# A broadcast operand by way of a staging buffer and a copy inside SBUF, with the stores and the weight loads in another order

**Profile.** How to read it: one execution, slowest core, us unless ns; L and a number is a source line. 1 busy time by engine, 2 the same in 40 slices (tenths; PEclk the granted TensorE clock), 3 DMA queues, 4 the chain that set the end, 5 groups by cost and what they waited for, 6 DMA issues and landing times.

```text
span 371.5 us, 5453 instructions; the slowest of 8 cores (365.5 to 371.5 us)
## 1 busy us (share of the span) xinstructions
PE 326.4 (88%) x1884; PEld 295.0 (79%) x1884; DVE 231.2 (62%) x198; ACT 154.6 (42%) x266; POOL 275.8 (74%) x213
## 2 busy tenths in 40 slices
PE   0065754979799999999999999999999999999997
PEld 0044543868699999999999999999999999999985
DVE  0402624186586868686868686868686886868510
ACT  1200313235272727272726263636363635454313
POOL 2874551539689898989898989898989693939630
PEclk9996796899899999999999999999999999999999
DMA  7679699699999999999899999898989899800000
GB/s 202 192 125 210 95 198 183 128 229 234 230 199 224 190 226 184 235 204 227 170 219 176 218 187 220 176 218 178 222 172 222 177 225 198 189 1 2 1 2 0
DMA packets 36562, 63.99 MB, mean 172 GB/s; under 512 B 21771, under 2 KB 25580, under 8 KB 36406
## 3 DMA queue, kind: packets, MB, share of 16 engines
q1 hardware_dynamic: 33106, 59.49, 75.5%
q10 hardware_dynamic: 868, 3.48, 3.0%
q0 software_dynamic: 2560, 0.66, 2.4%
HBM read 62.58 MB, written 1.03 MB: 171 GB/s over the span
## 4 chain that ended last, share of the span: by engine, by line
PE 73%; DMA 14%; SPq 9%; issue 1%; POOL 1%; DVE 0%; ACT 0%
PE z L526 15%; PE z L516 11%; PE z_odd L526 9%; PE z L533 8%; PE z_even L526 8%; DMA x_rows<-emb 7%; PE z_odd L533 5%; PE z_even L533 4%; PE z L545 4%; DMA pair<-x_rows 4%; SPq L297 4%; PE z_odd L545 2%; PE z_even L545 2%; SPq L286 2%; SPq L289 2%; DMA ids_sb<-in_ids_dram 2%
## 5 line engine op out<-in xcount | busy, mean ns | idle before, releaser
L350 POOL TENSOR_TENSOR low<-prod,high 128x768 fp32r<-128x768 f32 (+1 forms) x128 | 197.0, 1559 | 59.5 <-ACT high L418 58.6
L418 ACT ACTIVATE high<-prod 128x768 fp32r<-128x768 f32 (+1 forms) x128 | 91.0, 735 | 94.1 <-DVE prod L477 89.0
L477 DVE TENSOR_TENSOR prod<-xh,xk 128x1280 f32<-128x1280 f32 x64 | 92.0, 1482 | 34.2 <-ACT xk L371 28.0
L334 POOL DMA_INDIRECT emb<-in_table_dram,rows_sb x80 | 78.2, 977 | 14.8 <-issue 11.6
L526 PE MATMUL z<-prod,w_whole 128*128 128x256 f32 x320 | 81.6, 386 | 8.4 <-ACT direct L371 5.8
L516 PE MATMUL z<-prod,w_sb 117*128 117x256 f32 (+1 forms) x224 | 59.6, 411 | 13.6 <-DVE prod L477 7.7
L526 PEld LDWEIGHTS z<-prod,w_whole 128*128 128x128 f32 x320 | 56.9, 193 | 14.8 <-ACT direct L371 6.0
L477 DVE TENSOR_TENSOR prod<-pair,x_ps 117x1024 f32<-117x1024 f32 (+1 forms) x32 | 34.2, 1084 | 53.3 <-DMA pair<-x_rows 26.8
L516 PEld LDWEIGHTS z<-prod,w_sb 117*128 117x128 f32 (+1 forms) x224 | 44.0, 207 | 20.1 <-issue 14.5
L477 DVE TENSOR_TENSOR prod<-xh,xk_odd 128x1280 f32<-128x1280 f32 x32 | 46.3, 1483 | 14.7 <-POOL low L350 7.4
L533 PE MATMUL z<-high,w_high 128*128 128x256 f32 x160 | 53.9, 362 | 1.1 <-ACT high L418 1.1
(11 more groups left out here) (63 smaller groups left out, 290.4 us busy)
## 6 DMA issues: line engine op xcount, KB each, us to landing
xh<-x_rows SPq DMA_DIRECT2D x128, 320.0 KB
pair<-x_rows SPq DMA_DIRECT2D x48, 273.0 KB
x_three<-x_rows SPq DMA_DIRECT2D x48, 39.0 KB
xh<-in_w_dram ACTq DMA_DIRECT2D x2, 640.0 KB, 9.8
w_whole<-in_w_dram ACTq DMA_DIRECT2D x1, 1280.0 KB
emb<-in_table_dram,rows_sb POOLq DMA_INDIRECT x80, 8.2
wt_sb<-in_W_top_dram SPq DMA_DIRECT2D x2, 512.0 KB
x_rows<-emb SPq DMA_DIRECT2D x16, 32.0 KB
```

The lines of the kernel that those rows point to most:

```text
L334: pool.indirect_dma_start(emb[:, at, :], None, table, bass.IndirectOffsetOnAxis(ap=rows_sb[:, at:at + 1], axis=0)).then_inc(s_gather[at // ...
L350: pool.tensor_tensor(low_sub(s), prod_sub(s), high_sub(s).bitcast(F32), ALU.subtract).then_inc(s_low, 1)
L418: act.activation(high_sub(s), prod_sub(s), ACT.Copy).then_inc(s_high, 1)
L477: dve.tensor_tensor(prod_tiles(n), one, other.unsqueeze(1).broadcast_to([rows, many, W]), ALU.mult).then_inc(s_prod, 1)
```

**Timings so far.**

| what | value |
|---|---|
| time, median of 3 runs | 374.46 us (372.4 to 374.47) |
| the profiled execution | 373.29 us, its span 371.5 us on the slowest core |
| busy in the span | PE 88%, PEld 79%, POOL 74%, DVE 62%, ACT 42% |
| chain that ended last | PE 73%, DMA 14%, SPq 9% |
| transfers | 63.99 MB, 172 GB/s over the span |
| xh loads | 128 of 320 KB |
| pair0 loads | 48 of 273 KB |

**Task.**

```python
e = jnp.stack([tbl_f[ids[:, f]] for f in range(39)], axis=1)        # [b, 39, 16]
x0 = xk = e
for idx, (W, b) in enumerate([(w0, b0), (w1, b1), (w2, b2)]):       # W: [39, fk, 128], fk = 39, 64, 64
    z = relu(jnp.einsum('bhd,bkd,hks->bsd', x0, xk, W) + b[None, :, None])
    if idx != 2:
        xk = z[:, :64, :]
        direct.append(z[:, 64:, :])
    else:
        direct.append(z)
logit = jnp.sum(jnp.concatenate(direct, axis=1), axis=-1)           # [b, 256]
h = jnp.concatenate([logit, dense_ctx], axis=1)
y = relu(relu(h @ W_top1 + b_top1) @ W_top2 + b_top2) @ W_top3
```

**Patch.** xh no longer comes from device memory to its 128 partitions. Each part is loaded to a staging buffer, flat, on every eighth partition (16 partitions, 5 KB on each), and one transfer inside SBUF spreads it from there, each of the 16 to 8 neighbours. flat has four places, and its loads run two parts ahead. The store of the next chunk is issued between the pair0 loads and the xh loads of a chunk, in the first chunks too. The indices of the first chunk come in a load of their own, and the loads of the weights of layers 1 and 2 wait on ScalarE's queue for the first store. h1, h2 and y_sb lie in pair0 from now on, which makes room for flat.

```diff
@@ -63,6 +63,10 @@
 AHEAD = 3
 SLOTS = AHEAD * PARTS
 LAG = 2
+
+EACH = 8
+FLATS = 4
+LEAD = 2
 
 STEP = P // RW
 LOOKUPS = -(-FIELDS // STEP)
@@ -156,6 +160,7 @@
         pair0 = sb("pair0", [P, 2, T0, W])
         x0_three = sb("x0_three", [P, 2, W])
         xh = sb("xh", [P, SLOTS, GT, W])
+        flat = sb("flat", [P, FLATS, GT * W])
         prod = sb("prod", [P, PRODS, GT, W])
         high = sb("high", [P, HIGHS, MAX_SPLIT, W], F32R)
         low = sb("low", [P, LOWS, MAX_SPLIT, W], F32R)
@@ -168,9 +173,10 @@
         wt1_sb = sb("wt1_sb", [P, 2, H1])
         wt1d_sb = sb("wt1d_sb", [D, H1])
         wt2_sb = sb("wt2_sb", [P, M1, H2])
-        h1 = sb("h1", [P, M1, ROWS])
-        h2 = sb("h2", [P, M2, ROWS])
-        y_sb = sb("y_sb", [1, ROWS])
+
+        h1 = pair0[:, 0, 0:M1, :]
+        h2 = pair0[:, 0, M1:M1 + M2, :]
+        y_sb = pair0[0:1, 1, 0, :]
 
         bias_sb = small_sb[:, 0:3]
         bt1_sb = small_sb[:, 3:3 + M1]
@@ -192,7 +198,7 @@
         h2_ps = [b[:, 0:ROWS] for b in xk2]
         y_ps = z0[0:1, ROWS:2 * ROWS]
 
-        s_ids = sem("ids_loaded")
+        s_ids = [sem(f"ids_loaded{i}") for i in range(2)]
         s_rows = sem("table_rows_ready")
         s_w0 = sem("w0_loaded")
         s_stage = [sem(f"w_stage_loaded{i}") for i in range(PIECES)]
@@ -207,6 +213,7 @@
         s_x0 = [sem(f"x0_stored{i}") for i in range(2)]
         s_three = [sem(f"x0_three_loaded{i}") for i in range(2)]
         s_pair0 = [sem(f"pair0_loaded{i}") for i in range(2)]
+        s_flat = [sem(f"flat_loaded{slot}") for slot in range(FLATS)]
         s_xh = [sem(f"xh_loaded{slot}") for slot in range(SLOTS)]
         s_x0ps = sem("x0_ps_ready")
         s_xk1 = sem("xk1_ready")
@@ -237,7 +244,7 @@
             return (c * PARTS + part) % SLOTS
 
         def xh_loads(c):
-            return 2 * 16 * (c // AHEAD + 1)
+            return 16 * (c // AHEAD + 1)
 
         def z_of(layer, c):
             return (z0, z1, z2[c % 2])[layer][:, 0:W]
@@ -261,7 +268,8 @@
 
         @block.sync
         def _(sp):
-            sp.dma_start(ids_sb[:], ids).then_inc(s_ids, 16)
+            for i, some in enumerate((slice(0, LOOKUPS), slice(LOOKUPS, N_LOOKUPS))):
+                sp.dma_start(ids_sb[:, :, some], ids[:, :, some]).then_inc(s_ids[i], 16)
 
             def store_x0(c):
 
@@ -290,29 +298,47 @@
                                  bass.AP(x0_rows, x0_at(c, j * T0), [[W, FIELDS], [1, T0 * W]])
                                  ).then_inc(s_pair0[c % 2], 16)
 
+            def load_flat(at):
+
+                if at >= CHUNKS * PARTS:
+                    return
+                c, part = at // PARTS, at % PARTS
+                if at >= FLATS:
+
+                    old, old_part = (at - FLATS) // PARTS, (at - FLATS) % PARTS
+                    sp.wait_ge(s_xh[xh_slot(old, old_part)], xh_loads(old))
+                if part == 0:
+                    wait_stored(c)
+                for lo, field in ((0, 2 * part), (HALF, 2 * part + 1)):
+                    sp.dma_start(flat[lo:lo + HALF:EACH, at % FLATS],
+                                 bass.AP(x0_rows, x0_at(c, field * GT), [[0, HALF // EACH], [1, GT * W]])
+                                 ).then_inc(s_flat[at % FLATS], 16)
+
             def load_xh(c, part):
 
+                at = c * PARTS + part
+                load_flat(at + LEAD)
+                sp.wait_ge(s_flat[at % FLATS], 16 * 2 * (at // FLATS + 1))
+                if c >= AHEAD:
+
+                    sp.wait_ge(s_prod, INDEX[Group(2, c - AHEAD, part)] + 1)
                 slot = xh_slot(c, part)
-                for lo, field in ((0, 2 * part), (HALF, 2 * part + 1)):
-                    sp.dma_start(xh[lo:lo + HALF, slot],
-                                 bass.AP(x0_rows, x0_at(c, field * GT), [[0, HALF], [1, GT * W]])
-                                 ).then_inc(s_xh[slot], 16)
+                sp.dma_start(xh[:, slot], bass.AP(flat, (at % FLATS) * GT * W,
+                                                  [[EACH * FLATS * GT * W, P // EACH], [0, EACH], [1, GT * W]])
+                             ).then_inc(s_xh[slot], 16)
 
             store_x0(0)
-            load_pair0(0)
-            for part in range(PARTS):
-                load_xh(0, part)
-            store_x0(1)
-            load_pair0(1)
-            for part in range(PARTS):
-                load_xh(1, part)
-            store_x0(2)
-            store_x0(3)
-
-            sp.wait_ge(s_wlow, PIECES)
-            load_pair0(2)
-            for part in range(PARTS):
-                load_xh(2, part)
+            for c in range(AHEAD):
+                load_pair0(c)
+                if c == 0:
+                    for at in range(LEAD):
+                        load_flat(at)
+                store_x0(c + 1)
+                if c == AHEAD - 1:
+
+                    sp.wait_ge(s_wlow, PIECES)
+                for part in range(PARTS):
+                    load_xh(c, part)
             sp.dma_start(wt1_sb[:], wt1[0:2 * P, :].rearrange("(k p) m -> p k m", p=P)).then_inc(s_top, 16)
             sp.dma_start(wt1d_sb[:], wt1[2 * P:2 * P + D, :]).then_inc(s_top, 16)
             sp.dma_start(wt2_sb[:], wt2.rearrange("(k p) m -> p k m", p=P)).then_inc(s_top, 16)
@@ -321,11 +347,9 @@
                 if c + 1 < CHUNKS:
                     store_x0(c + 1)
                 for part in range(PARTS):
-
-                    sp.wait_ge(s_prod, INDEX[Group(2, c - AHEAD, part)] + 1)
                     load_xh(c, part)
             sp.wait_ge(s_ya, 1)
-            sp.dma_start(out.rearrange("b o -> o b"), y_sb[:]).then_inc(s_out, 16)
+            sp.dma_start(out.rearrange("b o -> o b"), y_sb).then_inc(s_out, 16)
             sp.wait_ge(s_out, 16)
 
         @block.gpsimd
@@ -335,13 +359,14 @@
                                         bass.IndirectOffsetOnAxis(ap=rows_sb[:, at:at + 1], axis=0)
                                         ).then_inc(s_gather[at // LOOKUPS], 16)
 
-            pool.wait_ge(s_ids, 16)
-
-            pool.tensor_tensor(rows_sb[:], ids_sb[:, 0, :], ids_sb[:, 1, :], ALU.add).then_inc(s_rows, 1)
-            pool.wait_ge(s_rows, 1)
+            for i, some in enumerate((slice(0, LOOKUPS), slice(LOOKUPS, N_LOOKUPS))):
+                pool.wait_ge(s_ids[i], 16)
+
+                pool.tensor_tensor(rows_sb[:, some], ids_sb[:, 0, some], ids_sb[:, 1, some], ALU.add).then_inc(s_rows, 1)
+                pool.wait_ge(s_rows, i + 1)
+                for n in range(some.start, min(some.stop, GATHER_FIRST * LOOKUPS)):
+                    look_up(n)
             at = GATHER_FIRST * LOOKUPS
-            for n in range(at):
-                look_up(n)
             for s in range(len(SUBS)):
                 pool.wait_ge(s_high, s + 1)
                 if s >= LOWS:
@@ -357,6 +382,7 @@
             act.dma_start(w0_sb[0:ROWS0], w0_fwd).then_inc(s_w0, 16)
             act.dma_start(w0_swapped[0:ROWS0], w0_swp).then_inc(s_w0, 16)
 
+            act.wait_ge(s_x0[0], 16 * 3)
             for i in range(PIECES):
                 act.dma_start(stage[i], w12[:, piece(i), :]).then_inc(s_stage[i], 16)
             act.dma_start(small_sb[:], small).then_inc(s_small, 16)
@@ -433,7 +459,7 @@
                 act.wait_ge(s_h2, m + 1)
                 act.activation(h2[:, m, :], h2_ps[m], ACT.Relu, bias=bt2_sb[:, m:m + 1]).then_inc(s_h2a, 1)
             act.wait_ge(s_y, 1)
-            act.activation(y_sb[:], y_ps, ACT.Copy).then_inc(s_ya, 1)
+            act.activation(y_sb, y_ps, ACT.Copy).then_inc(s_ya, 1)
 
         @block.vector
         def _(dve):
```

**Effect.** New time over old: 1.122, so slower.

The changed kernel takes 419.54 us (median of 4 runs, 418.68 to 420.73) against 373.43 us for the kernel before beside it: a ratio of 1.122, with a 95% interval from 1.1185 to 1.1255. It is 46 us slower.

The account below looks back on a forecast made before the run. Loads were taken to bind until about 98 us, then TensorE: 374.5 - 20.4 + 6 - 4 + 3 = about 359 us. With a clearly faster copy some of the 6 and 3 vanish: 354 us, range 343 to 368.

Parts of the forecast that it names:

- The first step: Before about 98 us loads bind: 57.8 us hold 37.4 us of work; at most 20.4 can be won, 273 behind stay.
- transfers fit under it: From about 98 us TensorE never rests; a chunk costs one period, 18.7 us, and the transfers fit within that.
- The step that the copy would be faster: Copying xh inside SBUF was expected to outrun the present loads, memory no longer being read 64 times over; no rate given.
- The step that waits for a staged landing: Waits for staged landings and the layers' own dependences in the first chunks were allowed 6 us of the 20.4.
- The step on the early start: First store moves up from 17.03 by about 4 us; 2.6 MB of weights behind it take back half or more, 3.
- The rival that was named: SBUF copy runs at 150 GB/s; a chunk's transfers take 23 us against 18.7; near 430 us; slower by over 1%: 0.07.

**Why the prediction was wrong.**

**The main cause.** The staging, not the new order, costs the time: with xh loaded directly again and the rest of the change kept, the kernel took 370.4 us, against 419.5 with the staging and 373.4 before. On the slowest cores 12.6 us of that loss come before layer 0 of chunk 3 (110.2 against 97.6 us) and 34 us behind it (307.2 against 273.2), where a chunk takes 21.5 us instead of 18.8 and TensorE is no longer full.

Two things lengthen a chunk. One is the work of the transfer engines. They were busy 0.95 of a chunk before, an estimated 17.8 us. With the staging they are busy 0.88 of 21.5 us, and 0.93 of 20.5 us with eight staging places, an estimated 19 us both times, just above the 18.7 us that TensorE needs. The other is SyncE's queue. A copy inside SBUF moves its bytes no faster than the direct loads did (the four of a chunk in a row took 13.5 to 14.1 us, the direct loads 11.9 to 13.7), and while it moves, the queue is held: the second transfer behind a copy takes mostly 2.2 to 2.5 us to issue instead of 0.6. With eight places and staging loads of 64 bytes the transfer engines had only an estimated 16.9 us of work in a chunk, and the chunk still took 20.4 us, 19.4 of them issuing: the hold by itself is enough to keep a chunk long. In the steady chunks of the changed kernel SyncE issues for 16.7 us and waits for most of the other 5 of 21.7 us; with direct loads it issues for 9.5 of 18.7 us. No run took the hold away and left the bytes of the copies, so what each of the two costs by itself is not shown. In the chain of what ended last SyncE's queue and the transfers have 76% in the changed kernel and TensorE 12%, where TensorE had 73%.

**What the parts are worth**, in the order in which they were taken away. Waits for a copy to land before its staging place is loaded again: with eight places instead of four these 51 us of waits went, and the kernel took 400.8 us, so 19 of the 49 us. The bytes of the staging loads, taken away next: 398.6 us, so 2 us; taken away first, with four places, they were worth some 12 us on the cores that kept a clock of 0.949 or more. The bytes of the copies, with the number and order of all transfers kept: without them too, 380.9 us and a TensorE that is never idle in the steady part, so 18 us. The remaining 10 us to 370.4 lie in the first three chunks, where that run still moved all bytes: it reached layer 0 of chunk 3 at 109.3 us instead of 97.6, and from there to its end it was as fast as the run with direct loads (271.4 and 273.2 us).

**The first step, that at most 20.4 us can be won in the first chunks and the 273 us behind them stay, failed in both halves.** The first half took the late start of the loads for the loss. With the loads of chunk 1 issued 2.8 us earlier and nothing staged, layer 0 of chunk 3 came only 0.7 us earlier (97.6 against 98.3). From 40 to 100 us the transfer engines were then busy all the time, at 215 to 220 GB/s: the bytes bound there, and not the start of the loads. The 20.4 us were also counted too high. The work of that stretch was set at two periods, 37.4 us, but TensorE is busy for 43.0 of the 57.8 us, at a granted clock of 0.88, which leaves 14.8. The second half did not stay either: from layer 0 of chunk 3 to the end it took 307 us instead of 273. The prediction read "transfers fit under it" from a full TensorE and went no further. How closely they fit stood in the trace of the kernel before: the transfer engines were busy 0.95 of the time from 180 to 300 us. A change that adds a second step, 0.33 MB and four more issues to each chunk had to be priced there first, and was not.

**The step that the copy would be faster failed.** It was held that memory, read 64 times over, was what slowed the loads. In the traces four copies in a row moved their 2.6 MB at 185 to 195 GB/s, and direct loads theirs at 192 to 221 GB/s. With hardly any bytes in the staging loads and the copies of the steady chunks TensorE was full again there, but the kernel still took 380.9 us. So even a copy at no cost in the steady part did not make this kernel faster; what one would give in the first three chunks is not shown. The Trainium skill has both a rate by which the step would have been right and a rule by which it is wrong. In "SBUF — State Buffer", section "Summary: rules for kernel authors", it says to reckon with 436 GB/s for a transfer from SBUF to SBUF; by that the four copies of a chunk would take an estimated 6 us, and these traces, with 13.5 to 14.1 us, disagree. Its section "Door 1: The DMA port swizzle" says that partitions whose numbers differ in certain bits only share a port, with about 27 GB/s for a port; by that formula every eighth partition reaches 8 of the 16 ports. An estimate from it, two engines to a port, is 5,120 bytes in 376 ns; the packets of the copy took a median of 388 ns where the staging loads were small, and some 205 to 215 ns with 7 to 10 engines at work, which agrees with it. The packets of the same size that came straight from memory took much the same, a median of 371 ns before the change and 364 with the new order alone, so the source in SBUF is not shown to be what slows the copy. Moving it to every seventh partition, which by the same formula reaches more ports, gave 413.3 instead of 419.5 us, so the source's place is a small part at most; the destination's was not tried.

**The step that waits for a staged landing, with the dependences of the layers, cost at most 6 us was mis-sized.** They were priced only in the first chunks, and there the staging cost 12.6 us in all. And the waits recur in each of the 16: taking away one kind alone gave 19 us.

**The step on the early start was right in kind and small.** The first store came 2.7 us earlier, not 4. The weights behind it were set at 3 us and took back more than was won at first. VectorE clears a part of them ahead of its first product, and waited for their load until 37.0 us in the changed kernel, where it had them at 16.5 before. So with the new order alone the first layer 1 matmul was at 47.6 us instead of 40.5. The kernel still ended 3 us sooner; that this is due to the store no longer standing behind the xh loads is argued and not shown by itself.

**The rival that was named** (a copy at 150 GB/s, transfers bound throughout, 430 us) came near in time and had the right place, but for half the reason, so its number is in part luck. The copy ran at 185 GB/s and more. The transfer engines had an estimated 19 us of work in a chunk, not 23, and were busy 0.88 of the time in the changed kernel and 0.78 with the four copies in a row. The rest is the queue that feeds them.

**What stays open.** Why the queue is held behind one or two copies of 640 KB, while eight loads of 320 KB went into it in 5.5 us, is not settled. Direct loads are held too where the transfer engines are full: in the first chunks, with the new order and no staging, the eight took 7.9 to 10.3 us. It is tied to bytes, since copies of 64 bytes a partition, in the same number and shape, were issued in 0.6 us with nothing held. Fewer copies are no help: half as many of twice the size took 426.9 us, though there the wait for the store's landing grew as well, from 13 to 62 us, so that run is no clean test of the hold. That issue and copying stand in line is read from the traces of two orders of issue; taking issues off SyncE's queue, say to ScalarE's, was not tried, nor was a destination order of other partitions. How the 49 us divide depends on the order in which the parts were taken away: with eight places, the staging kept and xh loaded directly it was 410.4 us, so the parts do not simply add.

**What to carry to other kernels.**

Before a load is turned into two steps, read the busy share of the transfer engines and of the issuing queue in the steady stretch, even where another engine is full: at 0.95 this kernel had no room for a second step, however few bytes it took from memory. Where loads start late, ask first whether the transfer engines would have room if they started early: here they were full, and 2.8 us of earlier loads gave 0.7. Price a copy inside SBUF by bytes like any load until a trace says otherwise. And look at how far the issuing queue runs ahead: here issue time was free only as long as large transfers already stood in the queue behind which it could hide.

**What was not expected of the hardware.**

Behind a copy of 640 KB inside SBUF, the second transfer that SyncE issues takes mostly 2.2 to 2.5 us instead of 0.6 us, even when it carries half a kilobyte. It does so in the first chunk too: at 38.7 us, where it took 2.36 us, the packet records show nothing else in flight. With the copy cut to 8 KB the hold is gone. A packet of 5 KB took a median of 388 ns with all 16 engines copying, and a median of 205 to 215 ns at the edges of a copy, with 7 to 10 of them at work.

In the run with small staging loads and four places, two cores of one die were granted a mean clock of 0.887 and 0.892 against 0.949 and more on the others. From 180 to 300 us they stood at 0.85, with TensorE busy for 120 of 120 us, where a core at 0.99 was busy for 114.4. A full TensorE at a lower clock says nothing of the transfers.
